# Two value rows on GpSimd in the first half, and another order for VectorE's scans, reciprocals and rests

## The diff under test

Four edits in the lists of the engines, with the same arithmetic.

1. `NE` goes from 6 to 8: ScalarE makes yh of rows 6 and 7 in steps 13 and 14. Their rests go to GpSimd (`pool_whole`), four times `half`, behind the last `select` and in front of `n_parts(1)`. VectorE makes rests of rows 0 to 5 only (`ND_Y`). GpSimd's later halves wait for VectorE's rest in front of them (`yl_ready`) and no longer for the reciprocal (`r_ready`).
2. TensorE does `score(30)` ahead of the last two expansions, and ScalarE `whole(1)` ahead of `powers(0)`.
3. VectorE does both scans of group 1 directly behind the last `add_lora`, and the other four small steps of group 1 between z, reciprocal and divisions of outputs 0 to 2.
4. In `output_pair` the rest `low_y(b + 4, 1)` moves from behind the four divisions to between the reciprocal and the first of them.

```diff
-    NE = 6
+    NE = 8
+    ND_Y = 6
...
+        def pool_whole(b):
+            return ND_Y <= b < NE
...
-            n_parts(1)
-            m_parts(1)
-
-            def half(b, k):
-                n = pool_halves(b)
-                pool.wait_ge(r_ready, k)
+            def half(b, s):
+                n = pool_halves(b) + (s if pool_whole(b) else 0)
                 if n == 0:
-                    pool.wait_ge(projected, B)
-                    pool.wait_ge(g_ready, 2)
+                    pool.wait_ge(projected, B - RING + 1)
+                    pool.wait_ge(g_ready, 1)
                 else:
                     pool.wait_ge(half_ready, n)
...
+            for b in range(ND_Y, NE):
+                for s in range(NS):
+                    half(b, s)
+            n_parts(1)
+            m_parts(1)
+            pool.wait_ge(g_ready, 2)
             for b in range(R0, B - 2, 2):
                 if pool_half(b + LEAD + 1):
-                    half(b + LEAD + 1, R0 + 1 + (b - R0) // 2)
+                    pool.wait_ge(yl_ready, dve_rows(b + LEAD + 1))
+                    half(b + LEAD + 1, 1)
...
+            score(B - 2)
             expand(B - 2, langs[0])
             expand(B - 1, langs[1])
-            score(B - 2)
...
+            whole(1)
             powers(0)
-            whole(1)
             powers(1)
             for b in range(B):
                 if b + 2 < B:
                     powers(b + 2)
-                if b < FIRST[1] - NE:
-                    high_y(NE + b)
...
-                if EARLY_STEP < p <= EARLY_STEP + NE:
+                if EARLY_STEP < p <= EARLY_STEP + ND_Y:
...
             add_lora(NP - 1)
+            maximum(1, 0)
+            maximum(1, 1)
...
                 if b + LEAD >= FIRST[1]:
                     low_y(b + LEAD, 0)
+                elif b == 0:
+                    maximum(1, 2)
+                elif b < 3:
+                    fraction(1, b - 1)
...
                 if b + LEAD >= FIRST[1]:
                     low_y(b + LEAD, 1)
+                elif b == 0:
+                    maximum(1, 3)
                 divide(b, k)
...
                 nc.vector.reciprocal(rz[:], zc[:]).then_inc(r_ready, 1)
+                low_y(b + LEAD, 1)
                 divide(b, k)
                 divide(b + 1, k)
-                low_y(b + LEAD, 1)
...
                 output(b, k)
-                if b == 0:
-                    maximum(1, 0)
-                    fraction(1, 0)
-                elif b == 1:
-                    maximum(1, 1)
-                    fraction(1, 1)
-                elif b == 2:
-                    maximum(1, 2)
-                    maximum(1, 3)
-                if b in (2, 3):
-                    for s in range(NS):
-                        low_y(NE + b - 2, s)
```

More of the change, by code:

```diff
@@ L233, in pool_half, with dve_rows @@
             return R0 + LEAD < b < B and (b - R0 - LEAD) % 2 == 1
+        def pool_whole(b):
+            return ND_Y <= b < NE
         def pool_halves(b):
-            return len([a for a in range(b) if pool_half(a)])
+            return sum(2 if pool_whole(a) else 1 if pool_half(a) else 0 for a in range(b))
+        def dve_rows(b):
+            return len([a for a in range(b) if not pool_whole(a)])
         def on_pool(b):
@@ L411, in _ @@
                     m_parts(0)
-            n_parts(1)
-            m_parts(1)
-            def half(b, k):
-                n = pool_halves(b)
-                pool.wait_ge(r_ready, k)
+            def half(b, s):
+                n = pool_halves(b) + (s if pool_whole(b) else 0)
                 if n == 0:
-                    pool.wait_ge(projected, B)
-                    pool.wait_ge(g_ready, 2)
+                    pool.wait_ge(projected, B - RING + 1)
+                    pool.wait_ge(g_ready, 1)
                 else:
                     pool.wait_ge(half_ready, n)
-                nc.gpsimd.tensor_scalar(half_y, x1[:, b, 1, :], g_col[:, 1, 1, local(b):local(b) + 1], None, ALU.mult
+                if pool_whole(b) and s == 0:
+                    wait_x1(pool, b)
+                nc.gpsimd.tensor_scalar(half_y, x1[:, b, s, :], g_col[:, group(b), s, local(b):local(b) + 1], None, ALU.mult
                                         ).then_inc(half_whole, 1)
@@ L426, in half @@
                 pool.wait_ge(yh_ready, b + 1)
-                pool.wait_ge(pooled, b - VY + 1)
-                nc.gpsimd.tensor_tensor(yl[:, b % VY, 1, :], half_y, yh[:, b % VY, 1, :].bitcast(fp32), ALU.subtract
+                if b >= VY:
+                    pool.wait_ge(pooled, b - VY + 1)
+                nc.gpsimd.tensor_tensor(yl[:, b % VY, s, :], half_y, yh[:, b % VY, s, :].bitcast(fp32), ALU.subtract
                                         ).then_inc(half_ready, 1)
+            for b in range(ND_Y, NE):
[4 more added lines that the diff above has]
+            pool.wait_ge(g_ready, 2)
             for b in range(R0, B - 2, 2):
                 if pool_half(b + LEAD + 1):
-                    half(b + LEAD + 1, R0 + 1 + (b - R0) // 2)
+                    pool.wait_ge(yl_ready, dve_rows(b + LEAD + 1))
+                    half(b + LEAD + 1, 1)
         @block.tensor
@@ L512, in pool_rows @@
                 pe.wait_ge(q_ready, b + 1)
-                pe.wait_ge(yl_ready, b + 1)
-                if pool_half(b):
-                    pe.wait_ge(half_ready, pool_halves(b) + 1)
+                if not pool_whole(b):
+                    pe.wait_ge(yl_ready, dve_rows(b + 1))
+                if pool_half(b) or pool_whole(b):
+                    pe.wait_ge(half_ready, pool_halves(b + 1))
                 if b == 0:
```

## What the kernel has to compute

```
x  <- x + (x A[lang]^T) B[lang]^T + emb[lang]            # rank 16, 4 languages
score = tanh(x W1 + b1) . v                              # one number per token
mask  = (l <= j) | (l >= j) | (l != j)   by prompt kind  # 256 x 256
p     = softmax over l of score[l] where mask
out   = x + (p x) / count_of_mask
```

## Where the time went without the edit

| what | value |
|---|---|
| median of 3 runs | 114.23 us (113.22 to 114.32) |
| the profiled execution | 114.72 us, span 113.0 us, the rest lies around the span |
| busy: PE / DVE / ACT / POOL | 103.9 / 97.2 / 80.7 / 46.7 us (92 / 86 / 71 / 41%) |
| granted TensorE clock, mean | 0.997 |
| largest shares of the chain that ended last | L453 26%, L858 18%, L814 9%, L462 8%, L471 6% |

### Profiler output for the unedited kernel

The page is one execution under the profiler, slowest core; times in us unless marked ns, Lnnn a source line. Parts: engine busy times, 40 slices in busy tenths (PEclk is TensorE's granted clock), DMA queues, the critical chain, the costliest instruction groups (busy, mean ns, idle before and its releaser), DMA issues.

```text
span 113.0 us, 2535 instructions
## 1 busy us (share of the span) xinstructions
PE 103.9 (92%) x609; PEld 81.7 (72%) x609; DVE 97.2 (86%) x230; ACT 80.7 (71%) x167; POOL 46.7 (41%) x105
## 2 busy tenths in 40 slices
PE   7989999999999999999899957999999999999940
PEld 2538798997899887777467735787788877788830
DVE  5632799999979999999939999599999999999991
ACT  2954853698899998855388764698999899897400
POOL 6627772255874673200030040045555554454300
PEclk9999999999999999999999999999999999999998
DMA  3989999999999999970002223441743454545545
GB/s 82 246 265 386 376 374 382 382 384 367 375 379 375 373 390 364 376 246 17 0 6 94 110 78 136 150 166 38 271 173 147 156 187 186 189 186 186 191 186 186
DMA packets 16247, 25.87 MB, mean 229 GB/s; under 512 B 1272, under 2 KB 10040, under 8 KB 16234
## 3 DMA queue, kind: packets, MB, share of 16 engines
q1 hardware_dynamic: 16116, 25.64, 64.1%
q10 hardware_dynamic: 118, 0.07, 0.2%
HBM read 17.25 MB, written 8.39 MB: 227 GB/s over the span
## 4 chain that ended last, share of the span: by engine, by line
PE 51%; DVE 35%; issue 9%; ACT 1%; DVEq 1%; POOL 0%; POOLq 0%
PE psum L453 26%; DVE o L858 18%; DVE yl L814 9%; PE psum L462 8%; PE psum L471 6%; PE psum L530 3%; PE psum L476 3%; DVE rz L886 2%; PE psum L544 2%; DVE rz L869 1%; DVE zc L878 1%; PE psum L537 1%; DVE zc L882 1%; DVE zc L865 1%; PE psum L503 1%
## 5 line engine op out<-in xcount | busy, mean ns | idle before, releaser
L530 PE MATMUL psum<-yh,q 128*128 128x258 f32 x128 | 34.7, 303 | 3.2 <-DVE o L858 2.7
L453 PE MATMUL psum<-xT,wsel 128*128 128x256 f32 x128 | 32.3, 392 | 0.3 <-POOL wsel L358 0.3
L530 PE MATMUL psum<-yl,q 128*128 128x258 f32 x128 | 32.1, 282 | 0.0
L530 PEld LDWEIGHTS psum<-yh,q 128*128 128x128 f32 x128 | 24.1, 188 | 7.5 <-issue 3.9
L657 ACT ACTIVATE yh<-x,g_col 128x258 fp32r<-128x258 f32 x64 | 28.8, 500 | 0.2
L453 PEld LDWEIGHTS psum<-xT,wsel 128*128 128x128 f32 x128 | 24.1, 194 | 5.5 <-issue 2.5
L858 DVE SCALAR_TENSOR_TENSOR o<-psum,rz,x 128x256 f32<-128x256 f32 x64 | 26.9, 477 | 0.6
L665 ACT ACTIVATE q<-psum 128x512 fp32r<-128x512 f32 x32 | 19.1, 597 | 10.2 <-PE psum L507 9.8
L530 PEld LDWEIGHTS psum<-yl,q 128*128 128x128 f32 x128 | 24.2, 189 | 0.0
L814 DVE SCALAR_TENSOR_TENSOR yl<-x,g_col,yh 128x258 fp32r<-128x258 f32 x53 | 23.8, 480 | 0.0
L358 POOL COPY wsel<-wall 128x256 f32 x32 | 13.7, 430 | 18.7 <-PE psum L453 14.9
(11 more groups left out here) (98 smaller groups left out, 86.2 us busy)
## 6 DMA issues: line engine op xcount, KB each, us to landing
x<-in_x_n SPq DMA_DIRECT2D x16, 512.0 KB, 8.5
out<-o SPq DMA_DIRECT2D x31, 256.0 KB, 2.0
xT<-in_x_t SPq DMA_DIRECT2D x15, 512.0 KB, 7.2
xT<-in_x_t SPq DMA_DIRECT2D x2, 256.0 KB, 4.6
out<-o SPq DMA_DIRECT2D x2, 128.0 KB, 1.8
o<-in_b_nat SPq DMA_DIRECT2D x1, 200.0 KB
w_in<-in_w_pack SPq DMA_DIRECT2D x1, 196.5 KB, 2.6
n_arg<-n_part SPq DMA_DIRECT2D x8, 4.0 KB
```

The lines of the kernel that those rows point to most:

```text
L453: last = nc.tensor.matmul(proj_ps[b // 2 % 2][:, b % 2 * S:(b % 2 + 1) * S], wsel[:, b % V, c, :], xT[:, b % RING, c, :], start=(c == 0), ...
L530: last = nc.tensor.matmul(pool_ps[SLOTS[b]][:, j, 0:DZ], q[:, b % V, s, j * P:(j + 1) * P], part_y[:, b % VY, s, :], start=(s + k == 0), s ...
```

## On the chip

Change in run time: -0.53%.

| | before | with the change |
|---|---|---|
| median (20 runs each) | 114.18 us | 113.68 us |
| ratio | | 0.9947, 95% interval 0.9925 to 0.997 |
| profiled execution, span | 114.72, 113.0 us | 114.17, 112.4 us |

The forecast was 113.6 us, and "within 1%" the likeliest case. The runs of each kernel scatter by about 1 us either way. One of the 20 runs with the change took 547.77 us; the ratio is of undisturbed runs, so it is not in it.

A forecast was written before the change was run, and what follows sets the result against it. VectorE was taken to bound the pairs (period 3.04 us), a slot ring close behind at 2.94. Hand-over -2.25 and pairs +1.7 gave -0.55, said as -0.6: profiled 114.72 to 114.1, median forecast 113.6 us, range 111.8 to 115.1.

The forecast's parts named there:

- within 1%: Whole kernel: the case of a time within 1% (1.1 us) of the kernel before, given a chance of 0.57.
- The ring: Pairs: output's divisions free row b + 3's slot, next z waits for that row; 2.94 becomes 3.20 us, +1.7 us in all.
- VectorE's own gain: Pairs: VectorE alone swaps a 0.20 us wait for a 0.08 step, 0.12 us less per pair, period 2.92.
- The hand-over: Outputs 0 to 5, up to the first pair: gains 2.4 us, less 0.15 for the port, so -2.25.
- The port in the first half: GpSimd multiplying beside VectorE's rests of row 5 starts the hand-over 0.15 us late; bounds 0 and 0.75.
- The score's price: End of first half: the score ahead delays expansions and the last `add_lora` by at most 0.59 us.
- Row 8's yh: Hand-over: ScalarE makes it from 64.44 to 65.35; called late next, with output 4's rest following from 65.3.
- n_parts(1) hidden, with 0.9 us to spare: First half: GpSimd's halves end about 55.5, before `n_parts(1)`, which cannot start before 56.4.
- ScalarE's price of 0: Steps 13 and 14: four new ScalarE instructions fall into idle time, price 0; without that cover 0.91 us per step.
- The ring has more slack: Rival, chance 0.17: divisions in the pairs may move 0.26 us without cost; total -2.2 to -3.8, centre 111.6 us.
- the port in every pair: Rival, chance 0.14: GpSimd holds the pair's last rest, period 0.15 us more, 3.37; total +1.1, 115.3 us.
- The hand-over gives less: Rival, chance 0.12: row 8's yh or the port moves the chain 1 us more; total +0.5, 114.7 us.

The follow-up runs named there:

- experiment 1: The changed kernel with its fourth edit taken back (rest behind the divisions, GpSimd waiting for the reciprocal): 112.07 us, ratio 0.9807 to the kernel before.
- experiment 2: The kernel before with the fourth edit alone, GpSimd waiting for the moved rest: 116.26 us, ratio 1.0165 to the kernel before.
- experiment 5: The changed kernel with the pair's last rest also moved ahead of the divisions: 118.0 us, ratio 1.0335 to the kernel before.
- experiment 7: The changed kernel with the moved rest between the two batches' divisions, GpSimd waiting for the reciprocal: 112.47 us, ratio 0.983 to the kernel before.
- experiment 10: experiment 1 with both rests of outputs 4 and 5 put behind the divisions: 111.49 us, ratio 0.9738 to the kernel before.
- experiment 8: experiment 1 with GpSimd's n_parts(1) held until both scans are done: 111.85 us, ratio 0.9804 to the kernel before.
- experiment 6: The changed kernel without GpSimd's second-half rests of odd rows 11 to 31: 114.12 us, ratio 0.9984 to the kernel before.
- experiment 9: experiment 1 with the reciprocal straight behind z and the pair's first rest behind it: 112.23 us, ratio 0.9817 to the kernel before.
- experiment 11: experiment 9 and experiment 10 together: 111.27 us, ratio 0.9744 to the kernel before.

## Afterwards

### Why the prediction was right, point by point

- **The ring.** The step on which all hung was that output b must be done before row b + 3, and so stands ahead of the next z. Forecast mean period 3.22, measured 3.215; +1.7 us forecast, +1.64 measured. Experiments 1 and 2 take the edit away and put it in alone (period 3.07 and 3.217), 5 doubles it (3.60), 7 moves it past the division that matters (no loss). The hop that I had put at 0.04 us as an estimate is 0.04.
- **VectorE's own gain is real and useless.** The step from reciprocal to rest takes 0.09 and from rest to division 0.37, in place of 0.20 and the rest's 0.38 behind the divisions, so its list is 0.12 us per pair shorter, as forecast. The trace shows it as idle time.
- **The hand-over.** Relative to the additions: row 2 6.02 us behind (6.0 forecast), row 5 10.67 (10.6), output 4 done 12.52 (12.5), first pair's z 15.60 (15.75). In this distance the gain was the 2.4 that I had before I took off 0.15 for the port, which acts in the first half.
- **The port in the first half was too small.** It measured 0.29 instead of 0.15. I had counted the rests of row 5 alone; those of row 4, at 47.93, fall beside a multiplication of GpSimd as well. The two pairs took 1.07 and 1.09 us instead of 0.87 each, 0.20 and 0.22 more, and 0.13 of that went into the last step, where VectorE had waited. So the hand-over with its price gained 2.11 where I had 2.25.
- **The score's price and the scan's stretch cancelled: luck.** I had the last addition end 2.94 us behind the start of the stretch and the scans 4.10 behind it. They ended 2.58 and 4.12 behind it: the score cost 0.23 and not 0.59, and the first scan took 0.36 more than I had.
- **Row 8's yh.** It did hold the first rest, from 65.27 to 65.48. But I called it "late next" as if it alone set the stretch. Experiment 10 gained 0.43 us with that yh unchanged, by taking the rests out of the way of outputs 4 and 5. It was the slots again, a ring of two in this part: I had followed them from output to row here, but had asked only in the pairs what the rests ahead of the divisions cost.
- **"n_parts(1) hidden, with 0.9 us to spare" was wrong.** The sum for GpSimd's halves did not come out even on paper: 48.0 and 6.7 us make 54.7, not 55.5. They ran from 47.85 to 56.10, with a wait of 1.19 for ScalarE's yh, and 0.46 us were to spare. It is hidden from the engines that wait for it, but it reads beside the scan, which took 1.03 instead of 0.67 us. It cost little, since z of output 0 had to wait for TensorE anyway: with the scan at 0.67 (experiment 8) it came no earlier.
- **ScalarE's price of 0** held: its four new instructions left it idle 0.41 and 0.31 us where it had idled 1.35 and 1.24.
- **What should show.** TensorE was to wait about 0.4 us per pair for a division: from 80.12 to 81.92 are 1.80 us, 0.39 more than the 1.41 that a row with its argument needs. GpSimd's subtractions did not lengthen (0.64 us). The wait before z was to be about 0.25 us with TensorE as releaser. It is 3.20 - 2.92 = 0.28, but the profile does not list it: part of it lies in the last rest's 0.56, and the gap left is small. With GpSimd's halves gone (experiment 6) it is listed, 0.20 a pair.
- **Rivals.** "The ring has more slack" and "the port in every pair" were both refuted, by 5 and 6. "The hand-over gives less" wanted 1 us less than forecast; it was 0.14 with the port.
- **The range** was said to take in the bounds, and does not. They reach from -2.6 - 1.6 = -4.2 to -1.5 + 3.3 = +1.8 us, 110.0 to 116.0, while I gave 111.8 to 115.1.

### What to carry to other kernels

Before a filler is put into the wait between two dependent steps, ask what else hangs on the last of them. If a buffer is freed there, the filler lengthens the ring through that buffer, by its full length less the wait it fills (here 0.38 + 0.08 - 0.20 = 0.26 us, of which 0.10 was slack, in each of eleven periods), even though its own engine gets shorter. Compare the ring with the engine's sum before choosing the place: put fillers behind the step that frees the buffer, and only what remains as slack ahead of it. "No idle time on the bottleneck" does not mean that it is the only bound; the second ring here was 0.1 us shorter and invisible.

### What the runs showed of the hardware

- VectorE's instructions with two inputs in SBUF took longer where they started inside an instruction of GpSimd, and not by all that was left of it. The scan that started 0.17 us into GpSimd's two-input subtraction (57.03 to 57.69) took 0.36 longer, of 0.49 left. The last rest of a pair, which starts 0.37 into a subtraction of 0.64 us (at 79.27 and 78.90), took 0.08 longer, of 0.27 left. Two rests behind each other, the first 0.05 into a 0.94 us multiplication (one tensor input), lost 0.22 of the 0.89 that were left, and one that started 0.73 into it (experiment 7) nothing of the 0.21. The Trainium skill (SBUF — State Buffer, SBUF: two separate sides) has the pair of ports as an exclusive lock for the whole instruction; the scan agrees roughly, the multiplication does not. Here the measurement decides: a bound, not a price.
- On VectorE a dependent step costs 0.12 us over an independent one: reciprocal to division 0.20, reciprocal to rest 0.08 to 0.09.
- The second half of this program starts anywhere within 1.3 us between profiles. Distances inside it agree far better: in the six profiles that share the list of the hand-over (the changed kernel and experiments 1, 5, 6, 7 and 9), the additions are 15.54 to 15.60 us ahead of the first pair's z. In experiment 11 this distance is 15.31, where experiment 10 has 15.11 with the same list; from z of output 0 (58.11 and 58.25) to the first pair's (69.17 and 69.31) both have 11.06. For effects under 1%, the distance between two instructions is the better instrument than the total, if a second starting point is tried too.
